# A graph network's last feed-forward with gates ahead, and a softmax chain cut into pieces between the adds

### Which function is being tuned?

```python
x = x + _L0_gnn_ref(xn, ..., src, dst) + _L0_mix_ref(xn[None], ...)[0]
x = x + _L0_ffn_ref(_layernorm(x, axis=-1)[None], ...)[0]
xn = _layernorm(x, axis=-1)
x = x + _L1_gnn_ref(xn, ..., src, dst) + _L1_mix_ref(xn[None], ...)[0]
x = x + _L1_ffn_ref(_layernorm(x, axis=-1)[None], ...)[0]

# _L1_gnn_ref
e = jax.nn.leaky_relu(el[src] + er[dst], NEG_SLOPE)
score = e @ attn
smax = jax.ops.segment_max(score, dst, num_segments=N)
ex = jnp.exp(score - smax[dst])
a = ex / jax.ops.segment_sum(ex, dst, num_segments=N)[dst]
out = jax.ops.segment_sum(el[src] * a[:, None], dst, num_segments=N)

# _L1_ffn_ref: shared 256 -> 256 -> 128 -> 256, 4 experts 256 -> 128 -> 64 -> 256, the best 2 of them
all_out = _experts_mlp(x, eW1, eb1, eW2, eb2, eW3, eb3)
shared = _shared_mlp(x, sW1, sb1, sW2, sb2, sW3, sb3)
gates = jax.nn.softmax(x @ gW + gb, axis=-1)
topv, topi = jax.lax.top_k(gates, TOPK)
topw = jax.nn.softmax(topv, axis=-1)
sel = jnp.take_along_axis(all_out, topi[:, :, None, :], axis=-1)
return shared + jnp.sum(sel * topw[:, :, None, :], axis=-1)
```

### Which lines change?

Layer 1's feed-forward: the transposes and gate logits go ahead, three tiles a slot, into two PSUM banks; the outputs follow five slots after. The four experts' second hidden layers are packed two by two into 128 partitions (the second weights padded with zeros), multiplied by the gate weights on VectorE before the last matmul, and all terms are summed in one PSUM bank, so that VectorE adds once per tile. Each tile's rows are stored when they are done. Most weights are loaded within the pass of layer 1, in place of the centred heads. In both passes the chain of a chunk is cut into `chain_a`, `chain_b`, `shift_a` and `shift_b`, with adds between. Layer 0's gathers wait for the step whose place they take instead of its group of five.

```diff
 # ffn_layer1
-    DEEP = 10
-    LAG = 8
+    OUT, DEEP, PER, BANKS = 5, 4, 3, 2
...
-        SLOTS_ = NODE_TILES + LAG + 3
+        SLOTS_ = NODE_TILES + OUT + 1
...
+        ahead = lambda s: [tile(PER * s + i) if s >= 0 else None for i in range(PER)]
+        norms = [range(0, 2), range(2, 5)] + [tiles_of(k) for k in range(1, T5)]
+        NORM_AT = {0: (2,), 2: (3,), 3: (4,), 5: (5,)}
+        gates_at = lambda s, lag: [k for k in range(T5) if (RING * k + RING - 1) // PER + lag == s]
 
         @block.sync
         def _(sp):
-            load(sp, ph)
+            sp.dma_start(b3[:, :], A["b3"]).then_inc(ph["last_in"], 16)
+            sp.dma_start(sW3[:, :], A["sW3"]).then_inc(ph["last_in"], 16)
+            sp.dma_start(W3[:, :, :], A["eW3b"]).then_inc(ph["last_in"], 16)
+            for t in range(NODE_TILES):
+                n = LAST_ROWS if t == NODE_TILES - 1 else P
+                sp.wait_ge(ph["x_done"], t + 1)
+                sp.dma_start(out[t * P:t * P + n, :], S.X[0:n, t, :]).then_inc(ph["out"], 16)
+            sp.wait_ge(ph["out"], 16 * NODE_TILES)
...
             def hidden2(t):
...
-                for e in range(E1):
-                    ins = mm(ps[0:EH2, 4, e * P:(e + 1) * P], S.fW2[:, e, :], e1[:, t % 2, e, :], start=True, stop=True)
+                for q in range(2):
+                    for m in range(2):
+                        ins = mm(ps[:, 4, (q + 1) * P:(q + 2) * P], S.fW2[:, 2 * q + m, :], e1[:, t % 2, 2 * q + m, :],
+                                 start=m == 0, stop=m == 1)
...
+            def weights_wide(t):
...
+                for q in range(2):
+                    ins = mm(ps[:, 5, (q + 1) * P:(q + 2) * P], spread[:, q, :, :].rearrange("e m p -> e (m p)"),
+                             wT[:, t % 2, :], start=True, stop=True)
+                ins.then_inc(ph["w_psum"], 1)
 
             def outputs(t):
...
-                for e in range(E1):
-                    ins = mm(ps[:, b[1 + e // 2], (e % 2) * D:(e % 2 + 1) * D], e2[:, t % DEEP, e, :], S.fW3[:, e, :],
-                             start=True, stop=True)
+                o = ps[:, 6 + t % 2, 0:D]
+                mm(o, s2[:, t % DEEP, :], sW3[:, :], start=True, stop=False)
+                mm(o, wT[:, t % 2, :], b3[:, :], start=False, stop=False)
+                pe.wait_ge(ph["weighted"], t + 1)
+                for q in range(2):
+                    ins = mm(o, ew[:, t % 2, q, :], W3[:, q, :], start=False, stop=q == 1)
                 ins.then_inc(ph["o_psum"], 1)
 
             for s in range(SLOTS_):
...
+                a = ahead(s)
+                transposes(a[0])
+                transposes(a[1])
+                hidden2(tile(s - 2))
+                gate(a[0])
+                transposes(a[2])
+                weights(tile(s - OUT + 1))
+                hidden1(tile(s - 1))
+                gate(a[1])
+                outputs(tile(s - OUT))
+                gate(a[2])
+                weights_wide(tile(s - OUT + 1))
...
+            def weighted(t):
...
+                v.tensor_tensor(ew[:, t % 2, :, :], e2[:, t % DEEP, :, :],
+                                ps[:, 5, P:3 * P].rearrange("p (q n) -> p q n", q=2), ALU.mult).then_inc(ph["weighted"], 1)
+
             def outputs(t):
...
+                v.tensor_tensor(S.X[:, t, :], ps[:, 6 + t % 2, 0:D], S.X[:, t, :], ALU.add).then_inc(ph["x_done"], 1)
...
             for s in range(SLOTS_):
...
+                for n in NORM_AT.get(s, ()):
+                    add_sums(n)
+                    normalise(n)
+                for k in gates_at(s, 1):
+                    shift(k)
+                    choose(k)
+                for k in gates_at(s, 2):
+                    weigh(k)
+                outputs(tile(s - OUT))
+                weighted(tile(s - OUT + 1))
...
 # score_mix_sum_layer0
             for g in range(GROUPS):
-                if g >= LANES:
-                    pool.wait_ge(ph["sums_psum"], GROUP * (g - LANES + 1))
-                    pool.sem_inc(ph["gather_gate"], 1)
                 for j in range(GROUP):
+                    if g >= LANES:
+                        pool.wait_ge(ph["sums_psum"], GROUP * (g - LANES) + j + 1)
+                        pool.sem_inc(ph["gather_gate"], 1)
...
-                if ends_chunk(s - 2):
-                    weights(s // CHUNK - 1)
                 weigh(s - WEIGH)
                 add(s - SUM, 0)
                 if ends_chunk(s - 1):
-                    shift(s // CHUNK - 1)
+                    shift_a(s // CHUNK - 1)
                 mix_a(2 * s)
                 add(s - SUM, 1)
+                if ends_chunk(s - 1):
+                    shift_b(s // CHUNK - 1)
                 mix_b(2 * s)
                 add(s - SUM, 2)
                 mix_a(2 * s + 1)
+                if ends_chunk(s):
+                    chain_a(s // CHUNK)
                 add(s - SUM, 3)
                 mix_b(2 * s + 1)
+                if ends_chunk(s):
+                    chain_b(s // CHUNK)
                 add(s - SUM, 4)
...
-                if ends_chunk(s):
-                    chain(s // CHUNK)
+                if ends_chunk(s - 1):
+                    weights(s // CHUNK - 1)
...
 # combine_score_mix_sum_layer1
+                if g == LOADS:
+                    sp.wait_ge(ph["hidden2_padded"], 1)
+                    loads = load(sp, ph)
...
                 add(s - SUM, 1)
+                if ends_chunk(s - 1):
+                    chain_a(s // CHUNK - 1)
                 dots(s, 0)
                 add(s - SUM, 2)
+                if ends_chunk(s - 1):
+                    chain_b(s // CHUNK - 1)
                 dots(s, 1)
+                add(s - SUM, 3)
                 if ends_chunk(s - 1):
-                    chain(s // CHUNK - 1)
-                add(s - SUM, 3)
+                    shift_a(s // CHUNK - 1)
...
                 if ends_chunk(s - 1):
-                    shift(s // CHUNK - 1)
+                    shift_b(s // CHUNK - 1)
...
                 total(s - SUM, 0)
                 z_rows(s + 1, 0)
+                if ends_chunk(s - 1):
+                    score_rows(s // CHUNK - 1)
                 total(s - SUM, 1)
                 z_rows(s + 1, 1)
-                if ends_chunk(s - 1):
-                    score_rows(s // CHUNK - 1)
```

More of the change, by code:

```diff
@@ L1069, in _, with transposes, gate @@
             mm, tr = nc.tensor.matmul, nc.tensor.transpose
[L1071 to L1085, removed]
+            def transposes(t):
+                if t is None:
+                    return
+                pe.wait_ge(ph["xf_ready"], t + 1)
+                if t >= BANKS:
+                    pe.wait_ge(ph["logits_kept"], t - BANKS + 1)
+                for c in range(2):
+                    ins = tr(ps[:, t % BANKS, c * P:(c + 1) * P], S.QF[:, t, c * P:(c + 1) * P], S.ident[:, :])
+                ins.then_inc(ph["xT_psum"], 1)
+            def gate(t):
+                if t is None:
+                    return
+                pe.wait_ge(ph["xT_ready"], t + 1)
+                for c in range(2):
+                    ins = mm(ps[:, t % BANKS, D:D + E1], xT[:, t, c, :], S.gW[:, c, :], start=c == 0, stop=c == 1)
+                ins.then_inc(ph["l_psum"], 1)
             def hidden1(t):
-                if t == 0:
-                    pe.wait_ge(ph["weights_in"], 16 * S.ffn_loads)
+                if t is None:
+                    return
                 pe.wait_ge(ph["xT_ready"], t + 1)
@@ L1107, in hidden2 @@
                 for c in range(2):
-                    mm(ps[:, 3, 0:P], S.sW2[:, c, :], s1[:, t % 2, c, :], start=c == 0, stop=c == 1)
-                for e in range(E1):
-                    ins = mm(ps[0:EH2, 4, e * P:(e + 1) * P], S.fW2[:, e, :], e1[:, t % 2, e, :], start=True, stop=True)
-                ins.then_inc(ph["h2_psum"], 1)
[L1113 to L1119, removed]
+                    mm(ps[:, 4, 0:P], S.sW2[:, c, :], s1[:, t % 2, c, :], start=c == 0, stop=c == 1)
@@ L1121, in outputs @@
+            def weights_wide(t):
+                if t is None:
+                    return
+                if t == 0:
+                    pe.wait_ge(ph["spread_made"], 1)
+                pe.wait_ge(ph["wT_ready"], t + 1)
+                for q in range(2):
+                    ins = mm(ps[:, 5, (q + 1) * P:(q + 2) * P], spread[:, q, :, :].rearrange("e m p -> e (m p)"),
+                             wT[:, t % 2, :], start=True, stop=True)
+                ins.then_inc(ph["w_psum"], 1)
             def outputs(t):
+                if t is None:
+                    return
+                if t == 0:
+                    pe.wait_ge(ph["last_in"], 48)
@@ L1150, in _, with root, copy_x, copy_w @@
             a = nc.scalar
[L1152 to L1168, removed]
+            def root(n):
+                g = norms[n]
+                act.wait_ge(ph["eps_done"], n + 1)
+                a.activation(rstd[:, g[0]:g[-1] + 1], rstd[:, g[0]:g[-1] + 1], ACT.Sqrt).then_inc(ph["sqrt_done"], 1)
```

(143 more changed lines are left out.)

108 lines of the change are left out of this document (50 added, 58 removed).

### Where does the old version spend its time?

How to read it: one execution, slowest core, us unless ns; L and a number is a source line. 1 busy time by engine, 2 the same in 40 slices (tenths; PEclk the granted TensorE clock), 3 DMA queues, 4 the chain that set the end, 5 groups by cost and what they waited for, 6 DMA issues and landing times. The chain is left out here.

```text
span 2183.6 us, 37505 instructions
## 1 busy us (share of the span) xinstructions
PE 1822.0 (83%) x9655; PEld 1474.3 (68%) x9656; DVE 1338.3 (61%) x4887; ACT 1114.0 (51%) x3172; POOL 925.5 (42%) x1028
## 2 busy tenths in 40 slices
PE   3888887777776379999999476999999999769996
PEld 3456665666654279999999365777777777568874
DVE  6568886667676631111111597999999999734443
ACT  2365557767764213233333232677777777645530
POOL 0757777756650011111111536777777777000000
PEclk8899988889888669999999798999999999889995
DMA  4645444434440545555554524454454555110001
GB/s 141 159 102 137 125 127 128 124 102 121 111 90 13 190 146 173 191 173 190 175 186 145 121 83 121 127 125 124 128 128 127 130 129 131 15 28 1 1 1 59
DMA packets 143864, 252.63 MB, mean 116 GB/s; under 512 B 36194, under 2 KB 98712, under 8 KB 143576
## 3 DMA queue, kind: packets, MB, share of 16 engines
q0 software_dynamic: 45408, 124.48, 22.3%
q1 hardware_dynamic: 89124, 118.57, 17.7%
q10 hardware_dynamic: 9172, 7.75, 1.1%
HBM read 229.87 MB, written 20.85 MB: 115 GB/s over the span
## 5 line engine op out<-in xcount | busy, mean ns | idle before, releaser
L1522 POOL DMA_INDIRECT re_mix_sum_xn_of_sources<-h_table,src_by_step x420 | 404.8, 964 | 230.1 <-issue 114.0
L2378 POOL DMA_INDIRECT _and_layer_el_of_sources<-el_table,src_by_step x420 | 401.8, 957 | 174.5 <-issue 94.4
L2041 PE MATMUL ps<-re_mix_sum_xn_of_sources,_mix_sum_weighted_onehot 128*128 128x257 f32 x840 | 289.0, 445 | 40.5 <-DVE edge_sums L1759 36.0
L2928 PE MATMUL ps<-_and_layer_el_of_sources,ance_and_weighted_onehot 128*128 128x257 f32 x840 | 261.5, 397 | 46.9 <-DVE xn_then_edge_sums L2730 44.5
L2894 PE MATMUL ps<-combine_and_layer_er,e_and_layer_dst_onehot_T 128*128 x840 | 259.4, 393 | 19.4 <-DMA _and_layer_el_of_sources<-el_table,src_by_step 16.5
L944 ACT ACTIVATE experts_hidden_T<-ps,experts_g_b_b 128x128 f32<-128x128 f32 x448 | 128.1, 368 | 270.6 <-PE ps L987 270.5
L1759 DVE TENSOR_TENSOR edge_sums<-edge_sums,ps 128x257 f32 x399 | 166.8, 418 | 125.7 <-PE ps L2041 92.9
L987 PEld LDWEIGHTS ps<-experts_xe_T,experts_expert_w 128*128 128x128 f32 x1792 | 211.2, 194 | 7.2 <-DVE experts_xe_T L910 3.1
L987 PE MATMUL ps<-experts_xe_T,experts_expert_w 128*128 128x128 f32 x1792 | 211.8, 277 | 3.7 <-DVE experts_xe_T L910 2.7
L2928 PEld LDWEIGHTS ps<-_and_layer_el_of_sources,ance_and_weighted_onehot 128*128 128x128 f32 x840 | 152.8, 193 | 89.3 <-DVE xn_then_edge_sums L2730 65.0
L2041 PEld LDWEIGHTS ps<-re_mix_sum_xn_of_sources,_mix_sum_weighted_onehot 128*128 128x128 f32 x840 | 149.5, 212 | 83.7 <-DVE edge_sums L1759 66.5
(11 more groups left out here) (449 smaller groups left out, 3222.5 us busy)
## 6 DMA issues: line engine op xcount, KB each, us to landing
experts_expert_w<-in_eW SPq DMA_DIRECT2D x56, 1024.0 KB, 5.0
score_mix_sum_rel_bcast<-rel_by_step_rows SPq DMA_DIRECT2D x84, 160.0 KB, 3.2
bine_and_layer_rel_bcast<-rel_by_step_rows SPq DMA_DIRECT2D x105, 128.0 KB, 3.1
expert_w<-in_eW SPq DMA_DIRECT2D x8, 1024.0 KB, 10.7
y_by_slot<-experts_y_rows ACTq DMA_DIRECT2D x56, 128.0 KB, 1.7
re_mix_sum_xn_of_sources<-h_table,src_by_step POOLq DMA_INDIRECT x420, 3.0
_and_layer_el_of_sources<-el_table,src_by_step POOLq DMA_INDIRECT x420, 3.1
h_table<-xn_and_x SPq DMA_DIRECT2D x5, 642.5 KB
```

What stands on the lines that cost most here:

```text
L1522: nc.gpsimd.indirect_dma_start(got[:, g % LANES, j, :], None, S.htab_dram, bass.IndirectOffsetOnAxis(ap=S.srcX[:, g * GROUP + j:g * GROUP ...
L2041: mm(ps[:, sums_bank(m), 0:D + 1], hotw[:, g % 2, j, :], got[:, g % LANES, j, :], start=True, stop=True).then_inc(ph["sums_psum"], 1)
L2378: nc.gpsimd.indirect_dma_start(got[:, g % LANES, j, :], None, S.eltab_dram, bass.IndirectOffsetOnAxis(ap=S.srcX[:, g * FOUR + j:g * FOUR + ...
L2928: mm(ps[:, sums_bank(m), 0:D + 1], hotw[:, g % 2, j, :], got[:, g % LANES, j, :], start=True, stop=True).then_inc(ph["sums_psum"], 1)
```

### What were the times without the change?

| what | value |
|---|---|
| median of the timed runs | 2191.37 us |
| the profiled execution | 2185.44 us |
| its span | 2183.6 us |
| mean granted TensorE clock | 0.908 |
| TensorE busy | 1822.0 us (83%) |
| VectorE busy | 1338.3 us (61%) |
| ScalarE busy | 1114.0 us (51%) |
| GpSimd busy | 925.5 us (42%) |

### What happened to the run time?

Change in run time: -2.8%.

The changed kernel takes 2130.52 us (median of four, 2127.0 to 2135.22) against 2191.16 us before in the same rounds: a ratio of 0.9719, 95% interval 0.9685 to 0.9754. That is 61 us less. The profiled execution's span went from 2183.6 to 2128.1 us, 55.5 us less.

What follows compares the result with a forecast made beforehand. The last phase's steady tile was taken as bound by TensorE, a pass as floored by GpSimd's gathers at about 527 us. Sum: 2191 - 51 (last phase) - 24 (passes) = 2116 us, range 2090 to 2143.

Steps and rivals of the forecast that it cites:

- The tail and the store of the last phase: Last phase: outputs lag five tiles, so about four run alone at 3 to 5 us each; last tile's store 4 us.
- The length of the last phase: Layer 1's feed-forward after the passes: 222 us, 51 us less, with 190 us for 25 tiles at full clock.
- Waits: Last phase: 6 us of first normalisation, 14 us of stalls, 4 us for the last tile's store.
- The lower clock: Last phase: 8 us added for time at low clock.
- Work per tile: Last phase: 8.25 us a tile becomes about 7.6, two output matmuls fewer (-0.96), two of 128 columns more (+0.45).
- The reason given for the early waits: Last phase: 14 us of stalls where VectorE normalises ahead of three gates a slot.
- The passes: Both layers' passes: split chains remove most of TensorE's waits for VectorE's adds; 15 us from layer 1, 9 from layer 0.
- The single gate of layer 0's gathers: Layer 0's pass: its gain was included in the 9 us, with no size of its own.
- The floor of the gathers: Both passes: GpSimd's 420 gathers at 957 ns plus some 0.3 us of issue make a floor of about 527 us.
- The forecast slower side: Last phase a serial loop above 10 us a tile, VectorE waiting for scores every chunk: about 2205 us; chance slower 0.02.

### Why was the prediction right, and where its terms were off?

**The outcome.** Forecast were 2116 us and a range of 2090 to 2143 us, clearly faster; measured were 2130.5 us, 61 us less instead of 75. The main cause of the gain is in two parts of about the same size. The last phase gave 29 us: in the changed kernel's profile it went from 272.8 to 244.3 us, and with both passes put back and only the feed-forward changed, the kernel took 2157.0 us beside 2186.3 us for the one before. The chain pieces between the adds gave the rest: 599.9 us against 619.3 us for layer 0's pass and 583.5 us against 593.9 us for layer 1's, and with both passes put back 622.8 and 599.4 us. The total fell inside the range although the last phase was forecast to give 51 us and gave little more than half of that.

**The tail and the store of the last phase: the mechanism held.** It was said that outputs five tiles behind instead of nine would leave few tiles alone at the lower clock, and that rows stored tile by tile would leave 4 us behind the last. (The store was read as 17 us before; it was 14.0 us, behind 3 us of VectorE's last adds.) The stretch of outputs alone went from 57.1 to 16.8 us, the store from 14.0 to 4.5 us. With the lag alone set back to nine the phase was 14.3 us longer, and tiles in the tail passed every 6.23 us; with one store at the end, 13.8 us passed between the last add and the kernel's end instead of 4.5. No run takes the rest of the feed-forward's change apart: the packed experts, the gates ahead and the earlier loads of the weights. What the lag and the store leave of the 29 us is about 5.

**The length of the last phase was mis-sized: 222 us forecast, 244.3 us measured.** Three terms of the sum make up the 22 us.
- Waits. TensorE stood 6.1 us before its first transpose (6 were allowed), 5.0 us after its last matmul (4 were allowed), and 21.6 us in between (14 were allowed): 32.7 us idle of 244.3, by the windows. That is 8.7 us above the 24 us of the sum.
- The lower clock, 8 us in the sum. In the changed kernel's last phase there are five stretches at the lower level:

```profile
1885.00:1902.50 17.50, 10.30 (x46) 9.16 (x47) 16.63 (x58) 3.40 (x14) 0.00 (x0) 0.51 0.08 24
1919.40:1922.90 3.50, 3.50 (x18) 3.50 (x18) 3.43 (x14) 0.38 (x1) 0.00 (x0) 0.51 0.02 5
1939.80:1943.30 3.50, 3.50 (x18) 3.42 (x19) 3.43 (x11) 0.53 (x2) 0.00 (x0) 0.51 0.02 5
1953.30:1960.50 7.20, 5.99 (x27) 5.52 (x28) 3.36 (x24) 2.32 (x9) 0.00 (x0) 0.53 0.05 18
2114.00:2123.20 9.20, 9.12 (x20) 4.78 (x18) 0.89 (x3) 0.09 (x1) 0.00 (x0) 0.50 0.04 15
```

  TensorE was busy 32.4 us in them (the first busy time of each row). The same matmuls take about twice as long there (2.02 us against 1.06 for the two expert matmuls), so by estimate the lower clock cost 16 us, 8 us above the sum. Only the last stretch is the tail; the other four lie in the first 77 us, among the waits.
- Work per tile. 7.6 us were forecast, down from 8.25. TensorE was busy 211.6 us; without the 16 us of the clock that is 7.8 us a tile, 5 us more over 25 tiles. The forecast's own terms (8.25, two 256-column matmuls fewer at 0.96 together, two of 128 columns more at 0.45) add up to 7.74 and not to 7.6, which is most of it. Single prices were off both ways: the two wide weight matmuls take 0.64 us in the chain of waits and the two expert outputs 1.06 us, where 0.45 and 0.96 were taken, and the packed second hidden layers of the experts, which had no term, take 0.89 us instead of 1.02. So the new arithmetic saved about 0.4 us a tile.

**The reason given for the early waits was at most a part of it.** VectorE's normalising ahead of three gates a slot was named. Of the 21.6 us, 8.8 us were waits for ScalarE's copy of a transposed tile, 7.3 us for ScalarE's copy of the logits out of one of two banks, 4.1 us for VectorE's gate weights and weighted rows, and 1.4 us for normalised rows after the first. What ScalarE does in that time is in the timeline of the changed kernel:

```profile
1913.44 1.28 ACT L1234 ACT_TABLE_LOAD   x1
...
1915.94 0.22 ACT L1234 ACTIVATE ffn_layer_logits<-ffn_layer_logits 128x20 f32<-128x20 f32 x1 [1.21 <-DVE ffn_layer_logits L1296]
...
1917.63 0.64 ACT L1190 ACTIVATE ffn_layer_xf_T<-ps 128x256 f32<-128x256 f32 x2
```

ScalarE loads the table for the exponential, waits for VectorE, waits again for VectorE's choice before a second exponential, and only then copies the tile that TensorE wants. VectorE itself had stood 10.24 us for a square root that ScalarE takes at the end of its slot's work; then it normalised five tiles (1.71 us) before it came to the logits. So normalising does stand in this chain, but VectorE's throughput does not set it: VectorE was busy 19.8 of the 40 us from 1910 to 1950. The table load fits what the Trainium skill says in "ScalarE activation tables: per-element evaluation and per-set limits" (section "What a function is on this engine"): functions of different sets lie one load of 1283 ns apart, and 1.28 us is the trace's number.

That the order on the two engines holds the early slots is borne out by one run. With only the second exponential moved one step later, the part of the phase up to the last hidden layer took 216.3 us, against 221.7 to 224.7 us in five kernels without that move, and VectorE's work was the same (67.7 us busy against 68.0). TensorE's idle time in that part fell by 2 us (26.5 to 24.5) and its busy time by 5 us (196.5 to 191.8) for the same matmuls, as it was busy 14 us at the lower clock there instead of 23. The whole phase hid the gain, 240.4 us against 240.7 to 244.3, as the tail fell to the lower clock sooner. How much of the 21.6 us of waits and of the clock behind them another order could still save stays open.

**The passes: 24 us forecast, about 30 us measured, but split the other way.** 15 us were given to layer 1 and 9 us to layer 0; it was 10.4 and 19.4 us. That the sum came near is luck, two errors of opposite sign. The single gate of layer 0's gathers had a part in the 9 us: with the old gate put back alone, nothing changed (598.8 against 599.9 us). With layer 0's chain alone put back its pass took 617.4 us, TensorE's wait for the adds went from 18.3 to 36.6 us, and the kernel's ratio to before from 0.9719 to 0.9823. Layer 1's chain was put back only together with layer 0's: its pass then took 599.4 us and the wait 43.9 us, against 583.5 and 31.7.

**The floor of the gathers was the right thing to name, and was used too little.** The gathers, at 946 ns and 0.30 us between, need about 524 us for 420. These are GpSimd's rows for layer 0's gathers in the changed kernel (minimum, median and maximum ns, first and last start):

```profile
L1585 POOL DMA_INDIRECT re_mix_sum_xn_of_sources<-h_table,src_by_step x420: 940/946/1315, 56.2 to 617.9; - x140
```

Layer 1's ran from 1316.9 to 1861.3 us before, 544 us, so there were 20 us of room, and they took 538 us after. Layer 0's ran 582.6 us before, 58 us above the floor, and 561.7 us after. The larger wait (44.5 us over layer 1's pass, 36.0 us in layer 0's) stood in the pass with the smaller room. Read that way the rows of before would have put the larger gain in layer 0. That the floor made the split is argued and not shown: no run changed the gathers' rate.

**The forecast slower side did not come.** It was a last phase at the pace of a serial loop through three engines, above 10 us a tile, and VectorE waiting for transposed scores in every chunk. A slot late in the body, without transposes and gates, takes 7.08 us, TensorE busy throughout, and in layer 0 the scan with which a chunk's chain starts waited in none of its 21 times. VectorE's earlier pieces did make TensorE wait longer for the exponentials in layer 0, 27.0 us instead of 15.2 (14.8 with layer 0's chain put back), so that part of the 17.7 us less of waiting for the adds was lost again. The pass gained 19.4 us in all, 12 us as less idle time and 7.4 us as fewer busy us of TensorE (501.1 to 493.7), with the granted clock 0.90 instead of 0.89.

### What carries over to other kernels?

Where a serial chain on one engine stands between two steps that another engine needs, its pieces can be laid between those steps; here that took 17.5 us out of a pass with no other change. Before giving the wait a price, take the span of the pass's slowest queue minus its count times its pace: here that room was 58 us in the pass that gained 19 us and 20 us in the one that gained 10, while the waits alone pointed the other way. In a pipelined phase look at what runs alone at its end: a lag of four slots was worth 14 us here, and storing tile by tile 9 us. Price the slots where the pipe fills as well: besides the waits, the lower clock there cost about 12 us. And compare stages cut at the same instruction, as a gain in the body can be hidden by the clock in the tail.

### What did the runs show of the hardware?

TensorE's granted clock fell in the tail of the last phase although it was busy most of the time. Before the change the 57.1 us of outputs alone had a granted clock of 0.58 with 50.9 us busy; TensorE waited 3.5 us for VectorE's adds before two tiles (up to 2.4 us, until 2124.8 us) about where the clock fell, and from 2126 us on the clock stayed at 0.50 with 40.9 of 43.6 us busy. In the changed kernel it was 1.00 from 1960.4 to 2113.9 us with 149.8 of 153.5 us busy; then the pair of expert matmuls went from 1.06 to 2.0 us, after two tiles with about 0.9 us of standing each. With both passes put back, the same four tiles ran at 1.00 and took 12.6 us; with the second exponential moved they had 0.59 and took 19.4 us. So the time of the same four tiles differs by 7 us between these runs. VectorE's add took 0.42 us at either clock.

Early in the phase the clock fell behind slots with waits: from 1903.4 to 1919.4 us it was 1.00 with TensorE busy 9.95 of 16 us, and from 1919.4 us on 0.51.

A gather costs GpSimd the same 946 to 949 ns (median) in both layers and in every variant, and the stretch between two is about 0.30 us when nothing holds it, whichever gate stands before it.

The same order of work took 593.9 and 599.4 us for layer 1's pass, and 583.5 to 589.0 us in six executions after the change, so the 10.4 us of layer 1 are known to about 5 us.
